# A gated recurrence whose biases move from ScalarE into PSUM, with a burst of spare products ahead of it

### Which function is being tuned?

```python
xr = jnp.einsum('tbd,dh->tbh', xt, W_ir) + b_ir
xz = jnp.einsum('tbd,dh->tbh', xt, W_iz) + b_iz
xn = jnp.einsum('tbd,dh->tbh', xt, W_in) + b_in

def step(h, inp):
    xr_t, xz_t, xn_t = inp
    r = jax.nn.sigmoid(xr_t + h @ W_hr)
    z = jax.nn.sigmoid(xz_t + h @ W_hz)
    n = jnp.tanh(xn_t + r * (h @ W_hn + b_hn))
    h_new = (1.0 - z) * n + z * h
    return (h_new, h_new)
```

### What does the change do?

The three biases are no longer loaded by `setup` as columns but by `local_attention` as rows beside `b_hn`. For every group three more products of a bias row with the row of ones add them into PSUM, and the two sigmoids and the tanh lose their bias operand. The feeding of the next group, which was one product in each of four steps (with 12 units of spare work), becomes one product in each of three steps (12 units) and two products in each of two steps (8 units). Ahead of the first group's products, and ahead of the waits for weights and constants, stand twelve spare products of 512 columns.

```diff
-    n.gru_b = sb("gru_b", [1, P])
+    n.gru_b = sb("gru_b", [1, 4, P])
...
-                sp.dma_start(n.gru_b[:, :], a["L0_cond2_b_hn"].rearrange("(r d) -> r d", r=1)).then_inc(n.load_later, 16)
+                for i, key in enumerate(("L0_cond2_b_hn", "L0_cond2_b_ir", "L0_cond2_b_iz", "L0_cond2_b_in")):
+                    sp.dma_start(n.gru_b[:, i, :], a[key].rearrange("(r d) -> r d", r=1)).then_inc(n.load_later, 16)
...
+    WARM = 12
...
-                pe.wait_ge(n.load_later, n.later_loads)
-                pe.wait_ge(const, 1)
-
                 def inputs(g, i):
...
-                    out = (pre_r[g % 2][:, 0:P], pre_z[g % 2][:, 0:P], nv[:, 1], nv[:, 0])[i]
+                    rv, zv = pre_r[g % 2][:, 0:P], pre_z[g % 2][:, 0:P]
+                    out = (rv, zv, nv[:, 1], nv[:, 0], rv, zv, nv[:, 1])[i]
                     if i < 3:
                         lhsT, rhs = n.gru_w[:, i, :], n.xT[:, P * g:P * g + P]
                     else:
-                        lhsT, rhs = n.gru_b[:, :], n.ones_row[:, :]
-                    nc.tensor.matmul(out, lhsT, rhs, start=True, stop=False, skip_group_check=True)
+                        lhsT, rhs = n.gru_b[:, i - 3, :], n.ones_row[:, :]
+                    nc.tensor.matmul(out, lhsT, rhs, start=(i < 3), stop=False, skip_group_check=True)
...
-                for i in range(4):
+                fill(4 * WARM)
+                pe.wait_ge(n.load_later, n.later_loads)
+                pe.wait_ge(const, 1)
+                for i in range(7):
                     inputs(0, i)
...
-                    elif g + 1 < GROUPS and 0 <= k - FEED < 4:
+                    elif g + 1 < GROUPS and 0 <= k - FEED < 3:
                         inputs(g + 1, k - FEED)
                         units = 12
+                    elif g + 1 < GROUPS and 3 <= k - FEED < 5:
+                        inputs(g + 1, 2 * (k - FEED) - 3)
+                        inputs(g + 1, 2 * (k - FEED) - 2)
+                        units = 8
                     fill(units)
...
-                    nc.scalar.activation(second(reset[s % 2][:, :]), gate_slot(pre_r, s), ACT.Sigmoid, bias=bir).then_inc(r_done, 1)
+                    nc.scalar.activation(second(reset[s % 2][:, :]), gate_slot(pre_r, s), ACT.Sigmoid).then_inc(r_done, 1)
                     act.wait_ge(z_pre, s + 1)
                     nc.scalar.activation(second(fresh[s % 2][:, :]), gate_slot(pre_z, s), ACT.Sigmoid,
-                                         bias=minus[:, 0:1], scale=-1.0).then_inc(z_done, 1)
+                                         scale=-1.0).then_inc(z_done, 1)
                     act.wait_ge(narg_done, s + 1)
                     nc.scalar.activation(first(mix[s % 2][:, :]), second(narg[s % 2][:, :]), ACT.Tanh,
-                                         bias=minus[:, 1:2], scale=-1.0).then_inc(n_done, 1)
+                                         scale=-1.0).then_inc(n_done, 1)
```

More of the change, by code:

```diff
@@ L51 @@
                       ("lq1", 1), ("lk1", 1), ("lq2", 1), ("lk2", 1), ("b1", E * NF), ("cond", B),
-                      ("router", E), ("gate", E), ("gir", 1), ("giz", 1), ("gin", 1)):
+                      ("router", E), ("gate", E)):
     ROWS[_name] = (_at, _count)
@@ L92, in allocate @@
     n.load_linear = ctx.enter_context(nc.semaphore("load_linear"))
-    n.later_loads = 16 * 13
+    n.later_loads = 16 * 16
     return n
@@ L101, in setup @@
              ("alpha", a["L1_cond_alpha"]), ("lq1", a["L1_attn_lambda_q1"]), ("lk1", a["L1_attn_lambda_k1"]),
-             ("lq2", a["L1_attn_lambda_q2"]), ("lk2", a["L1_attn_lambda_k2"]),
-             ("gir", a["L0_cond2_b_ir"]), ("giz", a["L0_cond2_b_iz"]), ("gin", a["L0_cond2_b_in"])]
+             ("lq2", a["L1_attn_lambda_q2"]), ("lk2", a["L1_attn_lambda_k2"])]
     with ExitStack() as local:
@@ L806, in gru_scan @@
         mix = [sb(f"mix{i}", [P, 16]) for i in range(2)]
-        minus = sb("g_minus", [P, 2])
         htok = [sb(f"htok{i}", [P, D]) for i in range(RING)]
@@ L932, in _ @@
                 act.wait_ge(const, 1)
-                bir = n.cols[:, ROWS["gir"][0]:ROWS["gir"][0] + 1]
                 def keep(g):
@@ L968, in _ @@
                 V = nc.vector
[L969 to L974, removed]
+                V.memset(reset[0][:, :], 0.0)
+                V.memset(reset[1][:, :], 0.0)
+                V.memset(fresh[0][:, :], 0.0)
+                V.memset(fresh[1][:, :], 0.0).then_inc(const, 1)
                 V.tensor_copy(second(at_step(0)), n.condT).then_inc(state, 1)
-                dve.wait_ge(const, 1)
                 dve.wait_ge(state, 1)
```

### Where does the old version spend its time?

How to read it: one execution, slowest core, us unless ns; L and a number is a source line. 1 busy time by engine, 2 the same in 40 slices (tenths; PEclk the granted TensorE clock), 3 DMA queues, 4 the chain that set the end, 5 groups by cost and what they waited for, 6 DMA issues and landing times. The chain is left out here.

```text
span 1698.6 us, 28619 instructions
## 1 busy us (share of the span) xinstructions
PE 1543.3 (91%) x10754; PEld 1103.8 (65%) x10754; DVE 758.6 (45%) x2445; ACT 636.1 (37%) x2046; POOL 129.8 (8%) x179
## 2 busy tenths in 40 slices
PE   7999989879999899999999986779999999866995
PEld 5666655537777666666666662558888888754663
DVE  2777768765445333333333328123333333565223
ACT  3211212135555344444444430224444434523442
POOL 0000000000000000000000001630000000003662
PEclk9998889889999999999999985779999999966998
DMA  4000000000000300000000000120000000001113
GB/s 147 1 1 1 0 1 1 1 0 1 1 1 1 112 6 6 6 7 6 6 6 6 6 7 1 39 72 21 23 24 20 26 14 2 1 1 45 43 43 92
DMA packets 35905, 33.81 MB, mean 20 GB/s; under 512 B 3548, under 2 KB 29624, under 8 KB 35640
## 3 DMA queue, kind: packets, MB, share of 16 engines
q1 hardware_dynamic: 27816, 20.37, 4.1%
q0 software_dynamic: 3840, 7.41, 1.5%
q10 hardware_dynamic: 4112, 4.19, 0.8%
HBM read 24.07 MB, written 7.90 MB: 19 GB/s over the span
## 5 line engine op out<-in xcount | busy, mean ns | idle before, releaser
L886 PE MATMUL gspare<-identb 128*128 128x512 bf16 x829 | 220.4, 378 | 0.0
L1567 PE MATMUL spare<-identb 128*128 128x128 bf16 x3166 | 218.2, 219 | 0.0
L1567 PEld LDWEIGHTS spare<-identb 128*128 128x128 bf16 x3166 | 201.8, 103 | 4.3
L288 PE MATMUL sc<-headsel,prod 128*128 128x128 f32 x1024 | 162.2, 312 | 0.7 <-DVE prod L433 0.7
L288 PEld LDWEIGHTS sc<-headsel,prod 128*128 128x128 f32 x1024 | 140.4, 215 | 26.0 <-issue 23.7
L898 PEld LDWEIGHTS pre_r<-hist,gru_w 128*128 128x128 f32 x512 | 77.0, 188 | 97.5 <-DVE hist L997 96.5
L951 ACT ACTIVATE reset<-pre_r,cols 128x8 f32<-128x8 f32 x256 | 68.6, 268 | 182.6 <-PE pre_r L898 182.6
L990 DVE TENSOR_TENSOR_SCAN narg<-reset,pre_n 128x16 f32<-128x16 f32 x256 | 47.7, 186 | 199.7 <-ACT reset L951 199.7
L1618 DVE TENSOR_TENSOR_SCAN targ<-gates,pairs 128x16 f32<-128x16 f32 x256 | 49.1, 192 | 140.9 <-ACT gates L1577 140.9
L886 PEld LDWEIGHTS gspare<-identb 128*128 128x128 bf16 x829 | 81.9, 110 | 41.2
L1537 PEld LDWEIGHTS s_pre<-s,wT 128*128 128x128 f32 x512 | 77.0, 190 | 41.0 <-ACT s L1580 40.3
(11 more groups left out here) (386 smaller groups left out, 2528.7 us busy)
## 6 DMA issues: line engine op xcount, KB each, us to landing
w<-in_L_ffn_W SPq DMA_DIRECT2D x1, 2048.0 KB, 10.7
raw<-in_L_ffn_wg SPq DMA_DIRECT2D x8, 256.0 KB, 3.1
raw<-in_L_ffn_wu SPq DMA_DIRECT2D x8, 256.0 KB, 2.8
raw<-in_L_ffn_wd SPq DMA_DIRECT2D x8, 256.0 KB, 2.6
wqkv<-in_L_attn_Wqkv SPq DMA_DIRECT2D x1, 1536.0 KB, 6.3
hrow<-htok SPq DMA_DIRECT2D x16, 64.0 KB, 1.5
frow<-ytok SPq DMA_DIRECT2D x16, 64.0 KB, 1.5
f_back<-frow SPq DMA_DIRECT2D x4, 256.0 KB, 3.8
```

The lines of the kernel that those rows point to most:

```text
L288: mm = nc.tensor.matmul(sc[:, :, :, :].rearrange("p i j h -> p (i j h)"), prod[u % 2][:, j, P * i:P * i + P], headsel[:, P - 2 * k:2 * P - ...
L886: nc.tensor.matmul(spare[:, :, :], n.identb[:, :], n.identb[:, :].unsqueeze(1).broadcast_to([P, 4, P]), start=True, stop=True)
L1567: nc.tensor.matmul(spare[:, 0:P], n.identb[:, :], n.identb[:, :], start=True, stop=True)
```

### What were the times without the change?

| what | value |
|---|---|
| median of 3 runs (lowest, highest) | 1699.24 us (1698.71, 1705.4) |
| profiled execution: time, span | 1700.33 us, 1698.6 us |
| TensorE matmul busy / weight loads | 91% / 65% of the span |
| VectorE, ScalarE, GpSimd busy | 45%, 37%, 8% |
| first state product of `gru_scan` | starts at 568.09 us |
| first product after its last step (L920) | starts at 999.89 us |
| granted TensorE clock, 500 to 1000 us | 1.00 in each stretch read |

### Faster or slower?

The edit cost 16.3% of the run time.

The changed kernel takes 1975.71 us (median of 10, 1972.15 to 1995.23). The ratio to the kernel before is 1.1635, 95% interval 1.1597 to 1.1672: it is 16% slower, where about 1% faster was forecast. Six of the 25 executions of the kernel before that are on record took 2004 to 2020 us too (in the two whose mean granted clock is on record it was 0.755 and 0.760, in place of about 0.93); no trace shows where they lost it, and the comparison leaves them out.

A forecast was written before the change was run, and what follows sets the result against it. The prediction took the first recurrence's engine-to-engine chain, 256 steps of 1.687 us with ScalarE on it, as the bound. Saving 23 us, less 4.5 and 2.9, gave about 15.5 us: 1684 us, range 1675 to 1696.

The forecast's parts named there:

- the term put at nothing: Burst ahead of the first recurrence: granted clock already 1.00 ahead of the stage, so the burst has nothing to give back.
- The forecast of the saving: First recurrence, z branch: sigmoid without bias operand takes 178 ns, not 268; one saving of 90 ns, 256 times, 23 us.
- the forecast of 15.5 us: Whole kernel: net gain, 23 us saved less 4.5 us for feeding and 2.9 us at the start.
- The costs it counted: First recurrence: 4.5 us for two bias products a step in 30 steps, and 2.9 us at its start.
- the forecast of 0.15 us: Steps feeding two bias products: they overrun the shortened step by about 0.15 us, in 30 steps, 4.5 us back.
- a forecast of 2.9 us: Start of the recurrence: burst of 2.6 us, some 0.5 us fitting idle time, plus about 0.8 us for three bias products.
- The rival that the forecast named: First recurrence: TensorE's work limits; only 106 steps shrink (9.5 us), feeding takes 7 to 10 back; about 1700 us; no separate chance.

### Why was the prediction wrong?

**The main cause.** The change adds the biases by fp32 products over a single row, two in each of two neighbouring steps, and these products cost TensorE its clock. With them the granted clock fell from 1.00 (2.4 GHz) to 0.50 (1.2 GHz) about 50 us into the recurrence and stayed there for 650 us, where a step takes 2.80 us in place of 1.53 us; the recurrence took 707.1 us against 431.8 us, 275.3 us more, and the span grew by 276.2 us. With the same products made over 128 rows, at the same places and beside the same spare work, the clock stayed at 1.00 and the kernel took 1664.48 us, 0.981 of the kernel before; with the three products left out it stayed as well (1667.49 us). Inside the recurrence the five traces of kernels that kept these products show six falls, and each came while a single-row product ran or in the step right behind one.

**The step that failed.** The forecast priced a bias product by its duration, about 0.4 us, and took the clock of 1.00 that the stage showed before the change as given; on that ground it said that the burst of twelve spare products ahead of the stage had nothing to give back. The price in time was about right; what failed is the term put at nothing, the effect on the clock. The clock depends on more than whether TensorE's records show it busy: they show it busy for 20.00 of 20.00 us in the window before the fall and in the one in which it fell. And the burst does give something: without it the clock fell in the first step of the recurrence, behind 1.37 us of idle time and four single-row products, and the kernel took 2006.32 us.

The Trainium skill, "TensorE: Matmul & The Clock Gate", section "What's actually happening", says that the clock is set by how busy TensorE has been recently. The idle time ahead of the fall without the burst would fit that; the fall of the changed kernel does not if "busy" is read as the busy time of a profile, and here the measurement decides.

**What it is not.** It is not the shorter step: with the bias operand put back on ScalarE and the bias products kept, the clock fell too (2003.36 us), and with short steps and no bias products it stayed (1667.49 us). It is not the smaller amount of spare work in the feeding steps (the two steps of a group that hold these products) alone: with 16 units in place of 8 the clock still fell (1929.98 to 2006.68 us), and with 8 units beside products over 128 rows it held. It is not a lasting hold either: with 32 spare products half way through the clock came back to 1.00, until it fell again behind later feeding steps (1940.35 us, one execution).

**Why it lasts.** At half the clock a step is paced by TensorE's own work, of which the four spare products take 1.66 of 2.80 us. In the changed kernel the clock did not rise in 650 us of such steps, and with the 32 spare products in a row it rose. The four spare products of a step, beside which the clock stayed at 1.00 with the products over 128 rows, did not bring it back, and made up most of the step while it was down.

**The forecast of the saving.** Without the bias operand ScalarE gets faster, and that shortens each step: this mechanism was right, and the size, 23 us, too small. A sigmoid without the bias operand took 178 ns in place of 268 ns, the 90 ns that the forecast counted. The Trainium skill, "ScalarE: Activation LUTs", section "What ACT_TABLE_LOAD costs", gives about 93 ns for such a per-partition operand, and the trace agrees. But a step at the full clock got shorter by about 0.15 us, from 1.68 to 1.53 us. The trace of the kernel before has:

```profile
902.49 0.39 PE L898 MATMUL pre_r<-hist,gru_w 128*128 128x8 f32 x2
...
904.17 0.39 PE L898 MATMUL pre_r<-hist,gru_w 128*128 128x8 f32 x2
```

From the start of the z sigmoid to that of the last scan it was 0.55 us and became 0.41 us, 0.14 us less: 0.09 us is the sigmoid, and 0.05 us more came because the scan begins 0.20 us after the multiply ahead of it in place of 0.25 us. That the tanh, which got shorter from 0.29 to 0.20 us, had been what this scan waited for last is the likely reason; no run separated it. With the products over 128 rows the kernel is faster by 1.9% (95% interval 1.6 to 2.2%), burst included; the forecast of 15.5 us was 0.9%.

**The costs it counted.** A feeding step with two single-row products took 1.75 us at the full clock, 0.2 us over the other steps, near the forecast of 0.15 us. The first product with the state came at 570.63 us in place of 568.09 us, 2.5 us later, against a forecast of 2.9 us. These terms were about right and do not matter beside the clock. The rival that the forecast named was that TensorE's spare and side work becomes the limit at the full clock, so that steps with side work do not shrink, with about 1700 us. That is not what happened: with the products over 128 rows a whole group of 16 steps, side work included, took 24.68 us (599.25 to 623.93), 1.54 us a step.

**What stays open.** A product over 128 rows differs from one over a single row in two ways: it uses all rows of the array, and it begins and is followed without the extra 0.1 us or so on either side (two of them in a step: 1.55 against 1.75 us). Which of the two the clock answers to was not separated. Full rows alone do not hold the clock: in the kernel before, right behind the last step, 16 fp32 products of 8 columns over 128 rows follow each other, TensorE is busy throughout by its records, and the clock fell from 1.00 to 0.50 there too:

```profile
999.89 7.11 PE L920 MATMUL pre_r<-cols,hist 128*128 128x8 f32 x32
...
1004.00:1005.00 1.00, 1.00 (x6) 1.00 (x6) 0.00 (x0) 0.00 (x0) 0.00 (x0) 0.55 0.00 0
```

Whether the idle time or the four single-row products lowered the clock without the burst is open as well.

### What carries over to other kernels?

Where a stage hangs on TensorE's clock, a change to what TensorE does must be judged by the granted clock after it and not only by the duration of what is added: here four single-row products of 0.31 to 0.33 us each, at the end of each group of steps, cost half of the clock for nearly all of the stage. A product that adds a bias row was better made over all partitions (the bias on every row, times 1/128): 1664.48 against 1975.71 us. And taking the bias operand off short ScalarE operations in a chain was worth more than the 90 ns of one, 0.15 us a step, once the sum was put into PSUM in a form beside which TensorE's clock held.

### What did the runs show of the hardware that was not expected?

TensorE's clock fell with no idle time in the records: busy for 20.00 of 20.00 us on either side of 620 us, at 1.00 and then 0.54. Next to products over 128 rows, a product of 128 columns over one row took 0.31 to 0.42 us from its start to that of the next product, and 0.22 to 0.23 us between two of its own kind; one over 128 rows took 0.22 to 0.30 us, so fewer rows were no saving of time. The changed kernel took 1972.15 to 1995.23 us in all ten timed executions, and the one without the bias products 1666.0 to 1668.3 us in all four; with more spare work beside the bias products the times lay far apart (1929.98 to 2006.68 us).
